# Attention and expert kernel: batch 1's projection and low parts moved ahead of the first scores

## Chip, core and metric

The kernel runs on one core of one Trainium2 chip. The metric is the time of the execution on the device in microseconds (us); lower is better. Engines: PE is TensorE, with its weight loads as PEld; DVE is VectorE, ACT is ScalarE, POOL is GpSimd, SP is SyncE, which issues nearly all transfers here.

## The reference

One layer on x of 32 batches x 256 tokens x 128 values, all in float32:

```python
x = x + attention(layernorm(x))   # 16 heads of 8 values
x = x + experts(layernorm(x))     # 8 experts of 512 hidden values, the best two of each token
# attention
Q, K, V = x @ W_Q.T, x @ W_K.T, x @ W_V.T          # per head
attn = Q @ K.T / sqrt(8) + slope[head] * min(k - q, 0)
attn = softmax(where(k <= q, attn, -inf))
out = (attn @ V) @ W_O.T
```

The change lies in the attention part alone.

## The kernel before, in words

The attention part goes through the batches in turns. `schedule` counts i from -3 to 35; turns -3 to 5 and the last ones are written out, those between run in a loop over two. Each turn i has two halves, h = 0 and 1, and every engine has its own `iteration(i, h, even)` with what it does in that half, in a fixed order written by hand. Semaphores tie the engines together. A batch passes through several turns. For batch n:

- normalised in turn n - 3, its transpose xnT made in the second half of that turn (L1083 on PE, L568 on ACT);
- **projected** in the first half of turn n - 2: `project` (L896 for the queries, L897 for the keys) writes Q and K into the PSUM bank X[1]. ACT copies their leading bits into hi (L548), DVE subtracts and writes the rest into lo (`low_parts`, L607);
- **written and read back**: SP writes hi twice and lo once (`write_roles`, L412, L413, L416; 256 KB each) into a DRAM image, and reads it back in the layout in which 8-value heads fill 128 partitions. The first set of reads, km and the dense queries (L396 and L389, four of 96 KB each), goes out in the second half of turn n - 2. The second set, qm and the dense keys (again L396 and L389), goes out in the first half of turn n - 1, ahead of the next batch's `write_roles`;
- **scores for the maxima** in turn n - 1: `for_max(u)`, u = 0, 1, 2, each with masks (L902 or L905) and two matmuls (L936) that read km. DVE takes the maxima (`maxima(g, u)`, L621), splits them (L628, L630), PE transposes them (L1035), ACT copies them (L544), SP sends that row into qm (L445);
- **scores for the exponentials** in turn n: `for_exp(u)`, L936 on qm, then the exponentials on ACT (L528), weighted values (L946, L949), output projection and the rest.

So turn -1 has the first scores at all: those for the maxima of batch 0. Turn 0 has `for_max` of batch 1 and `for_exp` of batch 0. Turn -1 is written out, and in it only `for_max`, the transposes of the maxima, and the projection of batch 1 exist on PE. PE's order in its first half is for_max(0), the maxima's transposes (in this half there are none yet), for_max(1), projection of batch 1, for_max(2). DVE's is maxima 0, normalise batch 2, maxima 1, low parts of batch 1, maxima 2, split.

`for_max(0)` of the first half waits until the first set of reads of that batch has landed (`s1_placed`). ACT's copy into hi waits until the image of the batch before it is written (`image_written`), as hi has one buffer. The image in DRAM has two, one for even and one for odd batches. `write_roles(n)` on SP waits for hi, then issues the two writes of it, waits for lo and issues the third; reads of batch n wait for all three to land. All these transfers are on SP's one queue. Behind the writes of batches 0 and 1 it also issues two small loads of constant rows each (L349, L352; 32 and 128 KB). The loads of x, four batches at a time (L328), are on the same queue, right behind the first set of reads. Ahead of turn -1, DVE clears the second key buffer (`clear_keys`, L758) and takes the statistics of batch 2 (L588, L592).

The second part of the kernel runs the experts; it starts when the attention and the routing of all batches are done.

Of the kernel before, what the change touches and what calls it, by code (L numbers as in the profile page):

```python
# [15 lines left out]
def build_program(nc, x_in, wq_in, wk_in, wv_in, wo_in, const_f32, const_bf16, const_dense, const_masked, ln_w_in, wg_in, bg_in, w1a_in, b1_in,  # L16
# [37 lines left out]
    with ctx:  # L54
# [3 lines left out]
        def sem(name):  # L58
            return ctx.enter_context(nc.semaphore(name))
# [45 lines left out]
        def wait(eng, semaphore, value):  # L105

            if not isinstance(value, int) or value > 0:
                eng.wait_ge(semaphore, value)

        with ExitStack() as part_a:  # L110
            def sba(name, shape, dt):
                return part_a.enter_context(nc.sbuf_tensor(name, shape, dt))
# [34 lines left out]
            ends = sba("ends", [1, 5, 2 * E], fp32)  # L147
# [82 lines left out]
            xnT_ready = sem("xnT_ready")  # L230
# [15 lines left out]
            lo_ready = sem("lo_ready")  # L246
# [13 lines left out]
            oT_ready = sem("oT_ready")  # L260
# [30 lines left out]
            def within(n):  # L291

                return not isinstance(n, int) or 0 <= n < NB

            def placed_by(n, par):

                return 64 * n + (64 if par else 128)
# [17 lines left out]
            def picks_at(i, even):  # L315

                return even and (not isinstance(i, int) or 4 <= i < LAST)

            def sends_at(i, even):

                return not even and (not isinstance(i, int) or 5 <= i < LAST)
# [260 lines left out]
            def _(dve):  # L582
# [50 lines left out]
                def weighted_values(i, t):  # L633

                    dve.wait_ge(oq_ps, 2 * i - 1 + t)

                    wait(dve, onT_ps, i - 1)
                    o = X[0][:, :].rearrange("p (h e) -> p h e", h=H)
                    nc.vector.reciprocal(rden[:, t, :], o[:, :, HD]).then_inc(rden_ready, 1)
                    dve.wait_ge(rden_ready, 2 * i - 1 + t)  # L640
                    tt(on[:, t, :, :], o[:, :, 0:HD], rden[:, t, :].unsqueeze(2).to_broadcast([P, H, HD]),
                       ALU.mult).then_inc(on_ready, 1)
# [58 lines left out]
                def pick_step(m, group2):  # L701

                    choice, r = divmod(m, 6)

                    if m == 0:
                        dve.wait_ge(lg_taken, group2 + 2)
                    else:
                        dve.wait_ge(picked, 12 * group2 + 2 * m)

                    def over_e(v):  # L710
                        return v.unsqueeze(2).to_broadcast([P, RT, E])
                    pref = preference.unsqueeze(1).to_broadcast([P, RT, E])
                    lg = rest if choice else logits
                    if r == 0:
                        done = reduce(first[:, choice, :], lg[:, :, :], AX.X, ALU.max)
                    elif r == 1:
                        if choice:
                            tt(gate[0][:, :], first[:, 1, :], first[:, 0, :], ALU.subtract).then_inc(gap_ready, 2)
                        done = tt(marks[:, :, :], lg[:, :, :], over_e(first[:, choice, :]), ALU.is_equal)
                    elif r == 2:  # L720
                        done = tt(marks[:, :, :], marks[:, :, :], pref, ALU.mult)
                    elif r == 3:
                        done = reduce(foremost[:, choice, :], marks[:, :, :], AX.X, ALU.max)
                    elif r == 4:
                        done = tt(top[:, choice, :, :], pref, over_e(foremost[:, choice, :]), ALU.is_equal)
                    elif choice == 0:
                        done = stt(rest[:, :, :], top[:, 0, :, :], -3e38, lg[:, :, :], ALU.mult, ALU.add)
                    else:
                        done = tt(chosen[:, :, :], top[:, 0, :, :], top[:, 1, :, :], ALU.add)
                    done.then_inc(picked, 2)  # L730
# [48 lines left out]
                def iteration(i, h, even):  # L779
                    g = 2 * i + 2 + h  # L780

                    def pick(*steps):

                        if h == 0 and sends_at(i, even):
                            for m in steps:
                                pick_step(m, i - 5)

                    if h == 0 and within(i - 2):
                        weighted_values(i - 1, 1)
                    if h == 1 and within(i - 1):  # L790
                        weighted_values(i, 0)
                    pick(0)
                    if within(i + 1):
                        maxima(g, 0)
                    pick(1, 2)
                    if h == 1:
                        if within(i - 2):
                            save_statistics(i, even)
                        if not isinstance(i, int) or i + 4 < NB:
                            if isinstance(i, int) and (i + 4) % XB == 0 and i >= 0:  # L800
                                dve.wait_ge(x_loaded[(i + 4) // XB], 16)
                            if isinstance(i, int) and i == STEADY - 1:
                                for m in range(3, NB // XB):
                                    dve.wait_ge(x_loaded[m], 16)
                            layer_stats(i + 4)

                    if h == 1 and picks_at(i, even):
                        scaled_rows(i)
                    if h == 0 and within(i + 3):
                        normalise(i + 3)  # L810
                    pick(3)
                    if within(i + 1):
                        maxima(g, 1)
                    pick(4)
                    if h == 0 and within(i + 2):
                        low_parts(i + 2)
                    if h == 1 and sends_at(i, even):
                        places_of_rows(i)
                    if h == 1 and picks_at(i, even):
                        rows_twice(i)  # L820
                    if h == 0 and within(i - 2):
                        add_attention(i)
                    pick(5, 6, 7)
                    if within(i + 1):
                        maxima(g, 2)
                        pick(8)
                        split_maxima(g)
                    else:
                        pick(8)
                    pick(9)  # L830

                    if h == 0 and within(i - 2):
                        second_stats(i)
                    pick(10, 11)
                    if h == 1 and picks_at(i, even):
                        take_logits(i - 4)
                    if isinstance(i, int):
                        start(i, h)
                schedule(dve, iteration)

                links = [0]
# [48 lines left out]
            def _(pe):  # L890
                pe.wait_ge(cf_loaded, 16)

                def project(par):

                    pe.wait_ge(wq_scaled, 1)
                    nc.tensor.matmul(X[1][:, 0:S], wq[:, :], xnT[:, par, :], start=True, stop=True)  # L896
                    nc.tensor.matmul(X[1][:, S:2 * S], wk[:, :], xnT[:, par, :], start=True, stop=True).then_inc(proj_ps, 1)  # L897
# [91 lines left out]
                def iteration(i, h, even):  # L989
                    par = 0 if even else 1  # L990
                    g_e = 2 * i + h
                    ends = isinstance(i, int)

                    def for_max(u):
                        if within(i + 1):
                            masks_for_max(i, h, u)
                            if u == 0 and h == 0:
                                if ends and i <= 0:
                                    pe.wait_ge(dense_set, 32)
                                    pe.wait_ge(rows_set[i + 1], 32)  # L1000
                                pe.wait_ge(s1_placed[1 - par], placed_by(i + 1, 1 - par))
                            scores(bank1, QUERIES, km, 1 - par, h, u, s1_ps)

                    def for_exp(u):
                        if within(i):
# [4 lines left out]
                                pe.wait_ge(max_placed[h], 16 * (i + 1))  # L1010
                            scores(bank2, KEYS, qm, par, h, u, s2_ps)

                    for_max(0)
                    if within(i - 1 + h):

# [20 lines left out]
                                                       parts[:, t, :, :, :].rearrange("p a g c -> p (a g c)").bitcast(fp32), ident)  # L1036
                        last.then_inc(maxT_ps, 1)
                    for_max(1)
                    if h == 0 and within(i + 2):

                        wait(pe, oT_ready, 2 * i)
                        if ends:
                            wait(pe, lo_ready, i + 2)
                        pe.wait_ge(xnT_ready, i + 3)
                        project(par)
                    if h == 1 and sends_at(i, even):

                        pe.wait_ge(oT_ready, cap(2 * i + 1, HALVES))
# [459 lines left out]
```

## Time and profile before

| | us |
|---|---|
| median of 3 runs | 1025.39 |
| lowest and highest run | 1020.77, 1026.69 |
| the profiled execution | 1023.83 |
| its span, first to last instruction | 1021.7 |
| PE busy | 909.6 (89% of the span) |
| DVE busy | 701.2 (69%) |
| ACT busy | 520.1 (51%) |
| POOL busy | 402.4 (39%) |
| mean granted clock of TensorE | 0.952 |

The profile is of one execution. Its times count from the first instruction. A row of the chain of waits or of the timeline has the start in us, the duration in us, and the instructions, merged where they follow each other. "DMA" with a tile in the chain is a transfer on the way, counted from the issue of the last of its kind to its landing. The granted clock is 1.00 at 2.4 GHz and 0.50 at 1.2 GHz.

### The profile page before, as it was taken

Reading aid. Unit: us, or ns where it says so; the run is one execution under the profiler, and the core shown is the slowest. Engines: PE = TensorE matmul, PEld = TensorE weight load, DVE = VectorE, ACT = ScalarE, POOL = GpSimd, SP = SyncE. Lnnn points to the kernel's source line nnn. Section 1 sums busy time; section 2 is a strip of 40 time slices with the busy share of each in tenths; the row PEclk is TensorE's granted clock in tenths of the full one; section 3 lists DMA queues with packets and bytes.
Section 4 is the critical chain, followed back from the end, with each engine's and each line's share of the span. In section 5 each row is a group of like instructions: output and inputs, shape, how many; then the busy total and the mean of one; then the engine's idle time right before and its main releaser. Section 6 shows DMA issues by size and latency. Waiting matters only on the chain.

```text
span 1021.7 us, 25287 instructions
## 1 busy us (share of the span) xinstructions
PE 909.6 (89%) x7110; PEld 697.8 (68%) x7111; DVE 701.2 (69%) x2047; ACT 520.1 (51%) x1052; POOL 402.4 (39%) x358
## 2 busy tenths in 40 slices
PE   1689999999999999999889971299999999999985
PEld 1456667666666676666567641188888888888884
DVE  4656878888888888888777746166666666666653
ACT  2255555555555555555545530155555555555553
POOL 3000121342243124313402335127766766666664
PEclk8799999999999999999989985599999999999998
DMA  6656656555555555556746342624344344344330
GB/s 180 164 159 183 191 158 171 159 172 152 164 168 159 148 164 170 163 145 169 207 141 178 99 136 100 230 43 62 44 57 63 47 56 63 47 59 56 38 40 6
DMA packets 115193, 125.31 MB, mean 123 GB/s; under 512 B 16436, under 2 KB 85812, under 8 KB 114740
## 3 DMA queue, kind: packets, MB, share of 16 engines
q1 hardware_dynamic: 90600, 107.64, 37.5%
q0 software_dynamic: 24544, 17.07, 12.0%
q8 instruction: 25, 0.41, 0.2%
q14 instruction: 24, 0.20, 0.1%
HBM read 77.19 MB, written 51.80 MB: 126 GB/s over the span
## 4 chain that ended last, share of the span: by engine, by line
PE 71%; issue 7%; DMA 7%; DVE 7%; POOL 3%; SPq 2%; ACT 2%; DVEq 1%; POOLq 0%; ACTq 0%
PE ab_ps L1385 18%; PE sc L936 12%; PE y_psb L1406 11%; PE x L946 5%; PE sc L902 5%; PE sc L905 4%; POOL expert_inputs L491 3%; PE x L949 2%; DMA dense<-roles 2%; PE x L1100 2%; PE x L1062 2%; DMA out_dram<-ys,result_now 2%; PE xt_ps L1395 2%; DVE negmax L621 2%; PE x L966 1%
## 5 line engine op out<-in xcount | busy, mean ns | idle before, releaser
L1256 POOL DMA_INDIRECT out_dram<-ys,result_now x142 | 227.2, 1600 | 149.1 <-DMA out_dram<-ys,result_now 57.9
L621 DVE TENSOR_REDUCE negmax<-sc 128x2 f32<-128x512 f32 (+1 forms) x384 | 245.8, 682 | 50.9 <-PE sc L936 47.0
L528 ACT ACTIVATE pk<-sc 128x512 f32<-128x512 f32 x384 | 209.0, 599 | 65.8 <-PE sc L936 60.0
L1385 PE MATMUL ab_ps<-xhl,w_now 128*128 128x512 f32 (+1 forms) x936 | 221.1, 384 | 8.2 <-DVE hT L1333 5.2
L1385 PEld LDWEIGHTS ab_ps<-xhl,w_now 128*128 128x128 f32 x936 | 163.3, 192 | 38.9 <-DVE w_now L1359 7.6
L1333 DVE SCALAR_TENSOR_TENSOR hT<-ab_ps,bias_now,sa 128x512 f32<-128x512 f32 (+1 forms) x156 | 109.3, 701 | 103.8 <-ACT sa L1302 75.3
L1302 ACT ACTIVATE sa<-ab_ps,bias_now 128x512 f32<-128x512 f32 (+1 forms) x156 | 100.8, 646 | 138.8 <-PE ab_ps L1385 135.9
L936 PE MATMUL sc<-km,dense 128*128 128x512 f32 x384 | 145.6, 460 | 24.6 <-DMA dense<-roles 24.6
L466 POOL TENSOR_SCALAR var_eps<-mean_var 128x2 f32<-128x2 f32 x32 | 6.1, 191 | 354.5 <-DVE mean_var L592 354.5
L936 PE MATMUL sc<-qm,dense 128*128 128x512 f32 x384 | 144.1, 456 | 0.0
L1406 PEld LDWEIGHTS y_psb<-w,hT 128*128 128x128 f32 x1136 | 132.7, 192 | 3.9 <-issue 1.3
L1406 PE MATMUL y_psb<-w,hT 128*128 x1136 | 133.5, 275 | 1.1 <-DVE hT L1333 1.1
L491 POOL DMA_INDIRECT expert_inputs<-xrows,slot_now x112 | 108.9, 973 | 56.7 <-issue 29.9
L534 ACT COPY oT<-x 128x512 f32<-128x512 f32 x64 | 37.5, 585 | 141.6 <-PE x L949 129.4
L905 PE MATMUL sc<-cb 128*128 128x256 bf16 x512 | 100.0, 275 | 1.2 <-DVE negmax L621 1.2
L936 PEld LDWEIGHTS sc<-km,dense 128*128 128x128 f32 x384 | 63.6, 195 | 37.2 <-issue 21.0
L946 PE MATMUL x<-pk,va 128*32 128x256 f32 x1024 | 81.2, 389 | 0.1
L902 PE MATMUL sc<-cb 128*128 128x512 bf16 x256 | 77.8, 386 | 0.0
L936 PEld LDWEIGHTS sc<-qm,dense 128*128 128x128 f32 x384 | 63.5, 192 | 10.9 <-issue 0.3
L905 PEld LDWEIGHTS sc<-cb 128*128 128x128 bf16 x512 | 45.0, 98 | 22.0 <-issue 15.4
L1292 ACT ACTIVATE w_now<-w,ln_w 128x1024 fp32r x39 | 44.5, 1142 | 22.9 <-issue 22.9
L1359 DVE SCALAR_TENSOR_TENSOR w_now<-w,ln_w,w_now 128x1024 fp32r<-128x1024 f32 x39 | 50.3, 1290 | 5.1 <-ACT w_now L1292 4.9
(141 smaller groups left out, 1134.5 us busy)
## 6 DMA issues: line engine op xcount, KB each, us to landing
dense<-roles SPq DMA_DIRECT2D x256, 96.0 KB
roles<-hi SPq DMA_DIRECT2D x64, 256.0 KB
km<-roles SPq DMA_DIRECT2D x128, 96.0 KB
qm<-roles SPq DMA_DIRECT2D x128, 96.0 KB
xg<-expert_inputs SPq DMA_DIRECT2D x32, 264.0 KB, 3.0
roles<-lo SPq DMA_DIRECT2D x32, 256.0 KB
out_dram<-xs SPq DMA_DIRECT2D x32, 128.0 KB, 2.9
w<-in_dram SPq DMA_DIRECT2D x16, 256.0 KB
```

The costliest lines, as they stand in the source:

```text
L491: nc.gpsimd.indirect_dma_start(xs_dram, bass.IndirectOffsetOnAxis(slots[:, choice, t:t + 1], 0), rows[:, t, choice, :], None).then_inc(sca ...
L528: nc.scalar.activation(out.rearrange("p g q -> p (g q)"), bank2(u, b), ACT.Exp).then_inc(exp_ready, 1)
L621: reduce(dst, src, AX.X, ALU.max, negate=True).then_inc(max_ready, 1)
L902: nc.tensor.matmul(bank, ident_bf, pattern, start=True, stop=False, skip_group_check=True)
L905: nc.tensor.matmul(diag, ident_bf, pattern[:, 0:2 * P], start=True, stop=False, skip_group_check=True)
L936: nc.tensor.matmul(bank_of(u, b), dense[:, par, p, w, b if u == 0 else u - 1, block], moving, start=False, stop=True, skip_group_check=Tru ...
L946: nc.tensor.matmul(X[1][32 * head:32 * head + 32, c * S:(c + 1) * S], va[:, par, 0, first_head + head, :], pk0[:, p, c, head, :], start=Tr ...
L1256: nc.gpsimd.indirect_dma_start(out_rows, bass.IndirectOffsetOnAxis(result_now[:, o, t:t + 1], 0), ys[:, o, t, :], None, bounds_check=TILES ...
L1302: nc.scalar.activation(sa[:, c % 2, 0:n[1] * P], ab_ps[c % 2][0][:, 0:n[1] * P], ACT.Silu, bias=bias_now[:, s, c:c + 1]).then_inc(silu_rea ...
L1333: stt(hT[:, s, c, 0:w], ab_ps[c % 2][1][:, 0:w], bias_now[:, s, FC + c:FC + c + 1], sa[:, c % 2, 0:w], ALU.add, ALU.mult).then_inc(h_ready, 1)
L1385: last_i = nc.tensor.matmul(ab_ps[c % 2][ab][:, 0:n[1] * P], w1_now[:, s, wpart, ab, c * P:(c + 1) * P], xhl[:, s, xpart, 0:n[1] * P], sta ...
L1406: last_i = nc.tensor.matmul(y_psb[o][:, t * D:(t + 1) * D], hT[:, o, c, t * P:(t + 1) * P], w2[:, bass.ds(e[0] * F + c * D, D)], start=c = ...
```

## The change

In turn -1 alone, and there in its first half, PE projects batch 1 ahead of for_max(0), and DVE makes the low parts of batch 1 ahead of the first maxima. The waits of both go with them. All other turns stay as they were, and the code of ACT, SP and POOL is untouched.

```diff
 # DVE, iteration(i, h, even)
                     if h == 1 and within(i - 1):
                         weighted_values(i, 0)
+                    ahead = isinstance(i, int) and i == -1
+                    if h == 0 and ahead:
+                        low_parts(i + 2)
                     pick(0)
                     if within(i + 1):
                         maxima(g, 0)
...
                     pick(4)
-                    if h == 0 and within(i + 2):
+                    if h == 0 and within(i + 2) and not ahead:
                         low_parts(i + 2)
 # PE, iteration(i, h, even)
+                    def project_next():
+
+                        wait(pe, oT_ready, 2 * i)
+                        if ends:
+                            wait(pe, lo_ready, i + 2)
+                        pe.wait_ge(xnT_ready, i + 3)
+                        project(par)
+                    ahead = ends and i == -1
+                    if h == 0 and ahead:
+                        project_next()
                     for_max(0)
...
                     for_max(1)
-                    if h == 0 and within(i + 2):
-
-                        wait(pe, oT_ready, 2 * i)
-                        if ends:
-                            wait(pe, lo_ready, i + 2)
-                        pe.wait_ge(xnT_ready, i + 3)
-                        project(par)
+                    if h == 0 and within(i + 2) and not ahead:
+
+                        project_next()
```

## Rows read from the trace of the kernel before

**Rows 1.** The page: its span and the chain's shares by engine.

```profile
span 1021.7 us, 25287 instructions
...
PE 71%; issue 7%; DMA 7%; DVE 7%; POOL 3%; SPq 2%; ACT 2%; DVEq 1%; POOLq 0%; ACTq 0%
```

**Rows 2.** The chain of waits, 7 to 45 us (start, duration, what).

```profile
13.10 2.75 DMA roles<-lo
...
24.57 1.19 PE sc L936 x2
...
27.07 0.85 PE x L896 x2
27.92 0.87 PE x L897 x2
...
29.61 0.38 SPq L412
...
30.62 2.72 DMA roles<-lo
...
33.49 0.30 SPq L396
...
36.31 5.86 DMA dense<-roles
...
42.30 1.19 PE sc L936 x2
```

**Rows 3.** The timeline, 0 to 70 us, all engines.

```profile
11.75 0.40 ACT L568 COPY xnT<-x 128x256 f32<-128x256 f32 x1
11.88 0.69 DVE L607 TENSOR_TENSOR lo<-x,hi 128x512 fp32r<-128x512 f32 x1 [1.41 <-ACT hi L548]
...
13.38 3.47 DVE L758 MEMSET km<- 128x4096 f32 x1 [0.80 <-issue]
...
17.33 0.25 DVE L592 BATCH_NORM_AGGREGATE mean_var<-stats 128x2 f32<-128x6 f32 x2
...
21.45 1.61 SPq L389 DMA_DIRECT2D dense<-roles  x4
...
32.21 0.36 ACT L544 CAST maxT<-x 16x256 fp32r<-16x256 f32 x1 [2.82 <-PE x L1035]
...
34.10 0.59 PE L902 MATMUL sc<-cb 128*128 128x512 bf16 x2
```

**Rows 4.** Stretches: window, length, busy of PE, PEld, DVE, ACT, POOL, clock, DMA share, GB/s.

```profile
16.00:19.20 3.20, 0.00 (x0) 0.00 (x0) 1.43 (x5) 0.00 (x0) 1.34 (x3) 0.50 0.52 104
...
24.50:28.30 3.80, 3.73 (x10) 2.72 (x11) 2.93 (x6) 0.00 (x0) 0.00 (x0) 0.50 0.74 176
28.30:29.60 1.30, 1.30 (x6) 0.70 (x3) 0.24 (x2) 0.58 (x1) 0.00 (x0) 0.56 0.08 28
29.60:33.40 3.80, 2.75 (x18) 1.84 (x18) 3.70 (x9) 0.39 (x2) 0.00 (x0) 1.00 0.71 241
```

**Rows 5.** The timeline of SP and of PE, 40 to 130 us.

```profile
54.11 1.55 SPq L396 DMA_DIRECT2D km<-roles  x4
...
60.18 1.22 PE L936 MATMUL sc<-km,dense 128*128 128x512 f32 x2 [2.67 <-DMA dense<-roles]
...
78.91 0.73 PE L936 MATMUL sc<-km,dense 128*128 128x512 f32 x2 [1.52 <-DMA dense<-roles]
```

**Rows 6.** SP's waits, 48 to 60 us (total, times, longest).

```profile
SPq L430 <- DMA roles<-lo: 4.0, 1, 4.0
```

**Rows 7.** PE's waits, 80 to 520 us (total, times, longest).

```profile
PE sc L936 <- DMA dense<-roles: 0.7, 1, 0.7
```

**Rows 8.** Stretches around turns 0 and 1, columns as in rows 4.

```profile
36.70:39.70 3.00, 0.00 (x0) 0.00 (x0) 0.00 (x0) 0.00 (x0) 0.00 (x0) 1.00 0.86 167
42.30:46.50 4.20, 4.20 (x12) 2.63 (x13) 1.80 (x4) 1.31 (x3) 0.00 (x0) 0.50 0.77 174
60.20:63.60 3.40, 3.40 (x30) 1.80 (x34) 1.80 (x4) 0.00 (x0) 0.00 (x0) 0.50 0.47 107
```

## The prediction

> **What bounds the kernel now.** I read the page first [rows 1]: the chain that ended last is TensorE (PE) for 71% of the 1021.7 us. The change touches one turn near the start, so I went on to the chain of waits in order of time [rows 2]. In its first 42 us it is not PE's work that counts but a loop through memory, once for each batch: projection, high parts (ScalarE), three writes to the DRAM image of the roles (SyncE, SP), their landing, eight reads of the roles, their landing, scores. For batch 0 the scores start at 24.57. Only behind the first scores does PE project batch 1 (the two L896 and L897 pairs, 0.85 + 0.87 us); hi follows, the writes are issued from 29.61 on, the last at 30.62, and land 2.72 us after that, the reads start at 33.49, the last is issued at 36.31 and lands 5.86 later, and at 42.30 PE starts turn 0. From 34.69 (the end of its last masks, L902 in [rows 3]) to 42.30 PE stands still: 7.6 us. So turn 0 starts when batch 1's roles are read, and nothing else is near.
>
> Later turns have the same loop with a smaller wait: turn 1 starts at 60.18 after 2.7 us and turn 2 at 78.91 after 1.5 [rows 5]. Each of those loops begins with a projection inside the turn before it, so they move with turn 0. In the 440 us from 80 on, PE waits for the roles once, 0.7 us [rows 7]. What turn 0 gains at its start should therefore stay in the end time.
>
> **The change part by part.** *The projection moves in front.* It needs xnT of batch 1 (copied at 11.75, 0.40 us long) and the lo of batch 0 (11.88 + 0.69 = 12.57) [rows 3]. It takes as long as in its old place, 1.7 us, so from 12.6 to about 14.5, and the masks of the first scores go behind it. Both are hidden by PE's wait up to 24.57; without that cover they would cost 1.7 us and more. Four matmuls go away between the second and third scores of the turn, 1.7 us; this shortens the turn to about 33.0 and is worth nothing directly, as the wait for the reads swallows it.
>
> *The high parts.* ScalarE's copy into hi still waits until batch 0's image is written, at 13.10 + 2.75 = 15.85 [rows 2]; ScalarE has nothing else then. hi is ready at about 16.5.
>
> *The low parts.* VectorE clears the second key buffer from 13.38 for 3.47 us and closes batch 2's statistics at 17.58 [rows 3]. Then it subtracts, 0.69 us, to 18.3. Behind it in VectorE's queue stand the first maxima, which can't start before PE's scores at 24.57: the new wait costs nothing, with 6 us to spare. POOL's work on batch 2 starts from the statistics, ahead of the subtraction, and doesn't move.
>
> *SP's queue.* Nothing is reordered there, and this limits the gain. SP issues batch 0's second set of reads (qm and dense keys) until 21.45 + 1.61 = 23.06 [rows 3] and only then comes to the writes of batch 1. Before, it stood there for hi until 29.6. Now hi and lo have long been there, so the three writes go out at 23.1, 23.5 and 24.1: 6.5 us earlier. The two small loads of constant rows (160 KB) follow and hold up nobody.
>
> *When the writes land.* This is the uncertain term. In an empty queue they land 2.75 us after the last begins (2.72 the second time) [rows 2]: 24.1 + 2.75 = 26.85, a gain of 33.34 - 26.85 = 6.5 us. But the queue isn't empty at 23.1. It holds what is left of batch 0's first reads, four batches of x and the second reads: the DMA engines' share is 0.74 from 24.5 to 28.3 and 0.08 after it [rows 4]. That is 2.8 us of all engines from 24.5 on. The writes with the constant rows took 0.71 x 3.8 = 2.7, of which 768 of 928 KB, 2.3 us, are the writes'. If the idle quarter of the engines is used, all is moved by 24.5 + 2.8 + 2.3 = 29.6. If the engine that is last with the reads is also last with the writes, by 28.3 + 2.75 = 31.05. A landing counts only when the slowest engine is through, so I take a value near the second, 30.6. The gain is 33.34 - 30.6 = 2.7 us.
>
> The Trainium skill (DMA: Bandwidth & Descriptors, Queues, rings and completion order) says that each DMA engine takes the descriptors of one ring in order. By it the writes land at up to 31.05 and the change gives 2.3 us; by the row of the empty queue it would give 6.5. That rule speaks against this change.
>
> *The reads of batch 1.* From their first issue to turn 0 they take 42.30 - 33.49 = 8.8 us. What follows them in the queue (maxima row, four batches of x, second reads) is the same after the change. Batch 2's took 60.18 - 54.11 = 6.1 [rows 5]; I keep 8.8, as it is this transfer's own, and 6.1 as an end. SP's next wait, for the maxima row, doesn't bind: it is ready at 32.57 now [rows 3], about 1.7 earlier then, and SP gets there at about 34.
>
> *TensorE's clock.* In PE's wait the granted clock was 1.00 from 36.7 to 39.7, and 0.50 (1.2 GHz) for the first 4.2 us of turn 0 [rows 8]. After the change the wait is 39.6 - 33.0 = 6.6 us instead of 7.6. Before, the clock was still up 5.0 us after the last matmul and down at 7.6; 6.6 is nearer to the latter, so I expect it to fall again and count nothing. The other end is 4.2 / 2 = 2.1 us more gain.
>
> **Sum.** Everything but the landing of the writes is zero: -2.7 us. The profiled execution took 1023.83 (span 1021.7 and 2.1 around it), which would become 1021.1. The median of the three runs is 1025.39, 1.6 above; against that, **1022.7**.
>
> **Rivals.** 1. *The writes overtake* (chance 0.10). They share the engines with the reads ahead of them and land at about 26.9; turn 0 starts at 35.8, 1025.4 - 6.5 = 1018.9, and 1016.8 if the clock also stays up through the wait of 2.8 us that is left. For: 26% of the engines' time is free from 24.5 to 28.3. Against: everything in the queue was issued earlier.
>
> 2. *The clock pays more than the queue* (0.17). Before turn 1 (60.18) PE waits 2.7 us, and just then the clock falls and is 0.50 for 3.4 us of full work [rows 8], which costs 1.7. The fall there follows a wait of 2.7 us, while in the wait before turn 0 the clock stayed up for 5.0; so it needn't come: 1025.4 - 2.7 - 1.7 = 1021.0. With the 2.1 of turn 0 as well it would be 1018.9. Against: the shift could as well bring a fall into the wait before turn 2.
> The Trainium skill (TensorE: Matmul & The Clock Gate, Wait — 56ns, not 53.3ns?) says that the number of slow matmuls changes from run to run of one kernel; by it this term would come and go between executions, which no run here shows yet.
>
> 3. *A late straggler* (0.10). The writes of batch 2, in an empty queue, kept SP waiting for 4.0 us [rows 6], against 2.75. Such a tail behind the reads puts the landing at 28.3 + 4.0 = 32.3 and more, and leaves about 1: 1024.4.
>
> 4. *Slower* (0.08). Writes between reads could go at the reads' pace. Its place is the queue from 24.5 on, and it decides if the writes land behind 33.34, where they landed before. The writes and constant rows are 241 GB/s x 3.8 us = 0.92 MB. At the 176 GB/s of the window before [rows 4] they take 5.2 us and end at 33.5: no gain. At the 104 GB/s while the first reads got going they take 8.8, end at 37.1, and turn 0 starts 3.7 late: 1029.1. Against: that window has its idle start in it.
>
> That the change does nothing it says is nearly excluded: xnT, lo and the buffers are free at 12.6.
>
> **How the numbers follow.** The forecast (0.55) is 1022.7, its own range 1020.5 to 1025. To hold 8 in 10 against rivals 1 to 4, with the 8.8 that may be 6.1 and runs that differ by up to 5.9 us, I give **1017.0 to 1027.0**. About 0.5% (5.1 us) is what a measurement of this kernel can tell from no change. Over 0.5% faster, under 1020.3, are rival 1 and rival 2 with both stretches, and a few lucky cases of the forecast: 0.20. Over 0.5% slower, above 1030.5, is the far end of rival 4 with the scatter of the runs on top: 0.05. Within: 0.75.
>
> **What would show it.** Right: the pairs L896 and L897 of batch 1 at about 12.6 and none in turn -1; L548 at 16, L607 at 17.6; the writes issued at 23.1 to 24.5 with no wait of SP for hi; the first reads of batch 1 at about 30.8; turn 0 at about 39.6; turn 1's wait still near 2.7 and all later turns 2.7 earlier. Wrong: reads before 28 (rival 1) or after 33.5 (rival 4); a granted clock of 1.00 throughout the first work of turn 0 or turn 1 (rival 2); a wait in turns 1 or 2 that has grown by what turn 0 gained, which would say that another loop, not this one, sets the start of the steady turns.

## The result and the profile after

The changed kernel took 1022.35 us, the median of 12 runs (1019.2 to 1026.69); the kernel before took 1026.95 beside it (12 runs). The ratio is 0.9957, 95% interval 0.9944 to 0.997. A second set of runs on another occasion (experiment e2) gave 0.9969, 0.995 to 0.9988. So the two sets put the change at 4.4 and 3.2 us, both under 0.5%; their intervals together reach from 1.2 to 5.8 us. The profiled execution took 1022.92, its span is 1020.8.

Line numbers of PE in the new kernel are shifted: L899 and L900 are the projection (L896 and L897 before), L939 the scores (L936), L905 and L908 the masks (L902 and L905). The timeline of the changed kernel, 10 to 39 us:

```profile
12.63 1.22 PE L899 MATMUL x<-xnT,wq 128*128 128x256 f32 x2 [0.97 <-DVE lo L607]
...
15.93 0.58 ACT L548 CAST hi<-x 128x512 fp32r<-128x512 f32 x1 [3.80 <-DMA roles<-lo]
...
17.50 0.66 DVE L607 TENSOR_TENSOR lo<-x,hi 128x512 fp32r<-128x512 f32 x1
...
23.29 0.38 SPq L412 DMA_DIRECT2D roles<-hi  x1
```

The projection stands at 12.63, hi at 15.93, lo at 17.50, and SP issues the first write at 23.29 in place of 29.61 [rows 2]. Its chain of waits from there to turn 0:

```profile
24.30 7.94 DMA roles<-lo
32.38 0.30 SPq L396
...
35.21 3.77 DMA dense<-roles
39.11 1.19 PE sc L939 x2
```

The writes that went out 6.3 us earlier land only 1.1 us earlier: 24.30 + 7.94 = 32.24 against 33.34 [rows 2]. The reads behind them take 39.11 - 32.38 = 6.7 us and not 8.8. Turn 0 starts 3.2 us earlier, 39.11 against 42.30. The next two turns, in PE's timeline:

```profile
58.34 0.93 PE L939 MATMUL sc<-km,dense 128*128 128x512 f32 x2 [3.18 <-DMA dense<-roles]
...
77.26 0.72 PE L939 MATMUL sc<-km,dense 128*128 128x512 f32 x2 [1.74 <-DMA dense<-roles]
```

Before, they started at 60.18 and 78.91 [rows 5]. In this pair of profiles turn 1 is 1.8 and turn 2 1.65 earlier. SP's only long wait from 20 to 40 us is now for the landing, where it had stood for hi:

```profile
SPq L430 <- DMA roles<-lo: 6.8, 1, 6.8
```

The stretches of the changed kernel (columns as in rows 4) show the queue in that wait, and TensorE's clock in turns 0 and 1:

```profile
24.90:28.30 3.40, 3.35 (x10) 1.95 (x11) 2.54 (x6) 0.00 (x0) 0.00 (x0) 1.00 0.91 217
28.30:30.90 2.60, 1.55 (x10) 0.93 (x10) 2.50 (x6) 0.05 (x1) 0.00 (x0) 1.00 0.81 277
30.90:32.20 1.30, 1.30 (x11) 1.08 (x10) 1.19 (x4) 0.50 (x2) 0.00 (x0) 1.00 0.16 54
...
39.10:43.00 3.90, 3.89 (x11) 2.41 (x12) 1.80 (x4) 1.31 (x3) 0.00 (x0) 0.50 0.82 204
43.00:45.80 2.80, 2.80 (x10) 1.89 (x9) 1.29 (x2) 0.45 (x1) 0.00 (x0) 0.64 0.37 97
...
59.00:62.30 3.30, 3.30 (x36) 1.60 (x35) 1.74 (x4) 0.25 (x1) 0.00 (x0) 0.53 0.66 198
```

From 24.9 to 28.3 the DMA engines are at 0.91 where they were at 0.74 [rows 4]: the writes do use the free part. They are nearly done by 30.9. Then, for 1.3 us, the share is 0.16, two or three of 16 engines, part of them already on the constant rows behind the writes, and SP waits for the last packets of the writes. (The clock column of this trace can't be trusted ahead of 28 us: it reads 1.00 from 24.9 on, but the first scores, at 24.95, take 1.19 us for the pair, as they did at 0.50 before.)

### The profile page after: what moved, and what is told of

It is laid out like the page before. It is cut to its first block, busy times and chain, and to the rows that moved or that the text cites. A ratio compares the mean times of both kernels' runs of the same rounds, so it can differ in the third digit from the quotient of the medians.

```text
span 1020.8 us, 25287 instructions
## 1 busy us (share of the span) xinstructions
PE 912.7 (89%) x7110; PEld 699.1 (68%) x7111; DVE 701.5 (69%) x2047; ACT 520.1 (51%) x1052; POOL 402.6 (39%) x358
## 4 chain that ended last, share of the span: by engine, by line
PE 68%; issue 8%; DVE 7%; DMA 7%; POOL 4%; SPq 3%; ACT 2%; DVEq 1%; POOLq 0%; ACTq 0%
PE ab_ps L1394 18%; PE y_psb L1415 11%; PE sc L939 11%; PE x L949 5%; PE sc L905 4%; PE sc L908 3%; POOL expert_inputs L491 3%; PE x L952 2%; PE x L1109 2%; DMA roles<-lo 2%; DVE negmax L621 2%; PE x L1071 2%; DMA out_dram<-ys,result_now 2%; PE xt_ps L1404 2%; PE x L969 2%
## 5 line engine op out<-in xcount | busy, mean ns | idle before, releaser
L939 PE MATMUL sc<-km,dense 128*128 128x512 f32 x384 | 146.1, 462 | 20.5 <-DMA dense<-roles 20.5
L939 PE MATMUL sc<-qm,dense 128*128 128x512 f32 x384 | 144.1, 456 | 0.0
L534 ACT COPY oT<-x 128x512 f32<-128x512 f32 x64 | 37.5, 585 | 144.0 <-PE x L952 131.8
L908 PE MATMUL sc<-cb 128*128 128x256 bf16 x512 | 100.0, 275 | 1.0 <-DVE negmax L621 0.7
L939 PEld LDWEIGHTS sc<-km,dense 128*128 128x128 f32 x384 | 63.9, 195 | 32.8 <-issue 16.8
L905 PE MATMUL sc<-cb 128*128 128x512 bf16 x256 | 78.3, 388 | 0.0
L939 PEld LDWEIGHTS sc<-qm,dense 128*128 128x128 f32 x384 | 63.5, 192 | 10.9 <-issue 0.5
L908 PEld LDWEIGHTS sc<-cb 128*128 128x128 bf16 x512 | 44.9, 98 | 22.3 <-issue 15.9
```

The lines of the kernel that those rows point to most:

```text
L905: nc.tensor.matmul(bank, ident_bf, pattern, start=True, stop=False, skip_group_check=True)
L908: nc.tensor.matmul(diag, ident_bf, pattern[:, 0:2 * P], start=True, stop=False, skip_group_check=True)
L939: nc.tensor.matmul(bank_of(u, b), dense[:, par, p, w, b if u == 0 else u - 1, block], moving, start=False, stop=True, skip_group_check=Tru ...
```

## The experiments

Two theories at the start. A: turn 0 starts when the roles of batch 1 have passed SP's queue, and the gain is what turn 0 gains. B: what moves the time is where TensorE's clock falls in turns 0 and 1. A third, C, came with them: the queue is full from 16 us on, and issuing earlier buys little. Each ratio is to the kernel before, timed beside it; the times in us are the landing of batch 1's writes and the start of each turn, from one profile each:

| kernel | writes land | turn 0 | turn 1 | turn 2 | ratio to before (95%) |
|---|---|---|---|---|---|
| before | 33.3 | 42.30 | 60.18 | 78.91 | |
| e1 before again | 33.7 | 41.67 | 60.61 | 80.44 | 0.9993 (0.9975 to 1.0011) |
| changed | 32.2 | 39.11 | 58.34 | 77.26 | 0.9957 (0.9944 to 0.997) |
| e2 changed again | 32.2 | 39.32 | 57.25 | 77.16 | 0.9969 (0.995 to 0.9988) |
| e3 projection alone | 32.7 | 39.97 | 58.26 | 77.54 | 0.9977 (0.9956 to 0.9997) |
| e4 writes first | 28.0 | 41.12 | 60.13 | 78.88 | 0.9987 (0.9969 to 1.0005) |
| e5 low parts alone | 33.9 | 41.94 | 59.72 | 79.49 | 0.9993 (0.9977 to 1.0009) |
| e6 x later | 30.4 | 37.50 | 55.88 | 75.33 | 0.9951 (0.9934 to 0.9969) |
| e7 two turns | 32.2 | 38.80 | 56.24 | 73.90 | 0.9948 (0.9928 to 0.9969) |
| e8 filled | 32.3 | 39.37 | 55.63 | 71.96 | 0.9912 (0.9892 to 0.9933) |
| e9 one dense transfer | 30.8 | 38.66 | 59.68 | 79.96 | 1.0097 (1.008 to 1.0113) |
| e10 before, filled | 33.5 | 42.60 | 60.22 | 76.29 | 0.9971 (0.9954 to 0.9988) |
| e11 all together | | 37.49 | 54.24 | 70.57 | 0.9934 (0.9917 to 0.9952) |
| e12 all, one dense transfer | 29.8 | 37.87 | 56.16 | 74.83 | 1.0071 (1.0047 to 1.0096) |

**e1, e2: both kernels again.** No edit.

> The kernel before, unchanged, as a control and for a second profile of it. Ratio 1.000, within 0.002. If the queue sets turn 0 (theory A), turn 0 starts at 42.3 within 0.7 us again and turn 1 at 60.2 within 1.5. If what moves the runs is where TensorE's clock falls (theory B), turn 0 starts at the same time but turn 1 or 2 differs by 1 to 3 us from the first profile.

> The changed kernel, unchanged, for a second profile and a second ratio. Theory A: ratio 0.9957 within 0.0015, turn 0 at 39.1 within 0.7 us, the writes of batch 1 landing at about 32.2 again behind one late engine. Theory B: turn 0 at 39.1 but turn 1 not at 58.3, by a clock that falls at another point.

Turn 0 is repeatable to 0.7 us, and the writes of the changed kernel land at 32.2 again. Turns 1 and 2 of one kernel differ by up to 1.5 us between executions. So theory A holds for turn 0, and something with the size of theory B rides on top. In e2 the clock was back at 1.00 earlier in turn 0 than in the first profile of the changed kernel, which had it at 0.50 to 43.0 and at 0.64 behind it, and turn 1 came 1.1 us earlier:

```profile
39.30:43.00 3.70, 3.68 (x12) 2.27 (x13) 1.80 (x4) 1.15 (x3) 0.00 (x0) 0.58 0.82 196
```

The profiles also show how little one pair of them says here: spans of 1021.7 and 1020.8 differ by 0.9, while the medians differ by 4.6.

**e3, e5: one half each.**

```diff
 # e3: DVE as before, PE as changed
-                    if h == 0 and ahead:
-                        low_parts(i + 2)
...
-                    if h == 0 and within(i + 2) and not ahead:
+                    if h == 0 and within(i + 2):
                         low_parts(i + 2)
 # e5: PE as before, DVE as changed
-                    if h == 0 and ahead:
-                        project_next()
...
-                    if h == 0 and within(i + 2) and not ahead:
+                    if h == 0 and within(i + 2):
                         project_next()
```

> Only the projection moves ahead; the low parts stay behind the second maxima. hi is written at 23.3 as in the changed kernel, lo is made at about 28.8 and its write issued at about 29.6. Theory A: that write lands in an empty queue 2.0 to 2.7 us later, at 31.7 to 32.3, so turn 0 starts at 38.7 to 39.4 and the ratio is that of the whole change, 0.996. If the low parts' move is what counts, turn 0 starts at 41 or later and the ratio is 0.998 or more.

> Only VectorE's low parts move ahead of the first maxima; the projection stays behind the second scores. The maxima of turn -1 then wait for hi at about 29.4 and end some 4.5 us later, at about 41. Theory A: the writes are issued at 29.6 as before, turn 0 starts at 42.3 within 0.8, and the ratio is 0.999 to 1.003. If VectorE's order is what counts, turn 0 is at 45 or later and the ratio is 1.003 or more.

With the projection alone, lo is made late (its write is issued at 29.07), but hi's two writes are out at 23.3, and turn 0 is at 39.97: 2.3 of the 3.2 us. Both came later than expected: lo's write landed 3.67 us after its issue, at 32.7 and not at 31.7 to 32.3, and turn 0 stands past the 38.7 to 39.4. The ratio, 0.9977, can't be told from the whole change's. With the low parts alone there is no gain, and no loss either: the maxima of turn -1 end late and PE's wait before turn 0 shrinks from 7.6 to 2.3, in which it all fits:

```profile
41.94 0.71 PE L939 MATMUL sc<-km,dense 128*128 128x512 f32 x2 [2.30 <-DMA dense<-roles]
```

That row also shows the clock: the pair takes 0.71 and not 1.19.

**e4: the writes ahead of the second reads.**

```diff
+                    early = isinstance(i, int) and i == -1
+                    if h == 0 and early:
+                        write_roles(i + 2, par)
                     if h == 0 and within(i + 1):
                         sp.wait_ge(image_written, 48 * (i + 2))
...
-                    if h == 0 and within(i + 2):
+                    if h == 0 and within(i + 2) and not early:
                         write_roles(i + 2, par)
```

> The changed kernel, and on SP in turn -1 the writes of batch 1 (with hi and lo long ready) are issued ahead of batch 0's second reads. Theory A: they are issued at 19.8 to 21.4, land at about 27, behind the first reads and x; batch 1's first reads are issued from about 27 and queue behind the second reads of batch 0; turn 0 starts at 34 to 37 and the ratio is 0.990 to 0.994. Theory B: turn 0 earlier, but the ratio within 0.001 of 0.9957. If the queue as a whole is full from 16 us on (theory C), turn 0 doesn't start before 38.

This is the run that taught most. Its chain:

```profile
20.88 7.12 DMA roles<-lo
28.15 0.30 SPq L396
...
30.98 10.01 DMA dense<-roles
41.12 1.19 PE sc L942 x2
```

The writes land at 28.0, 4.2 us earlier than in the changed kernel and 1 us later than expected. But the reads of batch 1, issued from 28.15, stand behind batch 0's second reads, and the last takes 10.01 us. Turn 0 is 2 us later than in the changed kernel, where theory A had expected 34 to 37 and a ratio of 0.990 to 0.994; the ratio 0.9987 matches the later start. The engines' share in the two stretches was

```profile
28.10:31.40 3.30, 3.12 (x12) 1.56 (x11) 3.20 (x8) 0.36 (x1) 0.00 (x0) 1.00 0.87 181
31.40:41.10 9.70, 2.11 (x14) 1.31 (x13) 3.83 (x11) 0.76 (x2) 0.90 (x2) 0.78 0.86 159
```

so the engines were 0.86 to 0.87 busy throughout, at 159 to 181 GB/s. Theory C, which had named a start behind 38, has its point here: little is left free in the queue, and what gains is the order in it.

**e6: less in the queue.** The load of x for batches 4 to 7 goes out one turn later, with the next load.

```diff
-                    if h == 1 and 1 <= i + 3 < NB // XB:
+                    if h == 1 and i == -1:
+                        load_x(XB, XB, x_loaded[1])
+                    if h == 1 and 2 <= i + 3 < NB // XB:
                         load_x((i + 3) * XB, XB, x_loaded[i + 3])
```

> The changed kernel with the load of batches 4 to 7 (512 packets of 1 KB in the queue ahead of the second reads and the writes) moved behind batch 1's first reads. Theory A, each DMA engine takes SP's transfers in order: the writes of batch 1 land 1.0 to 2.5 us earlier, at 29.8 to 31.2, turn 0 starts at 36.6 to 38.2 and the ratio is 0.9945 to 0.996. If the reads of the roles alone hold the late engines (theory C), the writes land within 0.6 us of 32.2 and the ratio stays at 0.997.

Taking 512 KB from ahead of the writes brings their landing 1.8 us forward:

```profile
23.78 6.62 DMA roles<-lo
30.54 0.30 SPq L398
```

Turn 0 starts at 37.50 and the reads take 7.0 us, as in e2 (6.7 in the first profile of the changed kernel). Of the 1.8 us, 0.5 is SP's own, which comes to the writes earlier (23.78 against 24.30). The rest is queue, inside what theory A expected. A queue that shared its engines between the transfers would gain from the missing 512 KB too, so this run alone doesn't show that they are taken in order.

**e7: the same move in turn 0 as well.**

```diff
-                    ahead = isinstance(i, int) and i == -1
+                    ahead = isinstance(i, int) and i in (-1, 0)
...
-                    ahead = ends and i == -1
+                    ahead = ends and i in (-1, 0)
```

> The same move in turn 0 too: batch 2 is projected ahead of turn 0's first scores, in PE's wait, and its low parts made ahead of turn 0's maxima. Theory A: SP issues batch 2's writes as soon as it has sent the second maxima row, at about 43.8 and not at 46.2; turn 0 starts at 39.1, turn 1 at 55.5 to 57.0 in place of 57.3 to 58.3, and the ratio is 0.994 to 0.9955. Theory B (the clock): ratio within 0.001 of 0.997, as the gain is lost to a lower clock in turn 0.

Turn 1 starts at 56.24, without a wait, and turn 2 is 3.4 us earlier than in the changed kernel. The ratio is 0.9948, as expected, and its interval overlaps the changed kernel's. But in turn 0 the low parts are no longer free. DVE stood for hi while maxima were there to be taken:

```profile
43.16 0.69 DVE L607 TENSOR_TENSOR lo<-x,hi 128x512 fp32r<-128x512 f32 x1 [7.81 <-ACT hi L548]
43.76 1.28 DVE L621 TENSOR_REDUCE negmax<-sc 128x4 f32<-128x512 f32 x2
```

**e8, e10: TensorE kept at work in the waits.** Matmuls of no use, overwritten later, stand ahead of the first scores of turns 0 and 1, in the changed kernel (e8) and in the one before (e10).

```diff
+                    if ends and h == 0 and i in (0, 1):
+                        if i == 0:
+                            pe.wait_ge(lo_ready, 2)
+                        else:
+                            pe.wait_ge(oT_ready, 1)
+                        for _ in range(24 if i == 0 else 10):
+                            nc.tensor.matmul(X[1][:, :], ident_bf, causal, start=True, stop=True)
                     for_max(0)
```

> The changed kernel with 24 matmuls of no use ahead of turn 0's first scores and 10 ahead of turn 1's, so that TensorE works through its two waits. Their results are overwritten. If the low clock at the start of turns 0 and 1 costs what the rows say (2.1 and 1.7 us), turn 0 starts at 39.1 to 39.4, turn 1 about 2 us earlier than 58.3, turn 2 about 3.5 earlier, and the ratio is 0.993 to 0.995. If the next transfers swallow it, the waits grow by as much and the ratio is 0.9965 to 0.998.

> The kernel before with the same 24 and 10 matmuls of no use ahead of turns 0 and 1. Theory A: the move's 3 us and the clock's gain add up, so turn 0 starts at 42.3 and the ratio is 0.003 above that of the changed kernel with them (0.9912), 0.994 within 0.002. If the fill gains by other means, such as the phase of the clock in later turns, the ratio is within 0.001 of 0.9912.

In e8 the clock stays up through both turns:

```profile
39.40:43.00 3.60, 3.60 (x19) 2.65 (x20) 3.03 (x6) 1.53 (x4) 0.00 (x0) 1.00 0.83 181
55.70:59.00 3.30, 3.30 (x43) 2.02 (x43) 1.80 (x4) 0.92 (x2) 0.00 (x0) 1.00 0.57 151
```

Turn 0 starts where it did (39.37), turn 1 2.7 and turn 2 5.3 us before the changed kernel's. The ratio is 0.9912, the lowest of all, with an interval that overlaps those of e7 and e11. The gain is larger than expected. For turn 0 the changed kernel shows why: its clock was low for 5.9 us, up to 45.0, and not for 4.2 as in the trace before. In turn 1 the rows don't give it all: from its start to that of turn 2 pass 16.3 us in e8 and 16.1 in e10, against 18.9 in the changed kernel and 18.7 in the one before, where a clock of 0.50 for 3.4 us makes 1.7. What the other 0.9 us are wasn't tried. In e10 the 24 matmuls left 2.67 us of the longer wait open, the first pair of scores still took 0.71 us, and then the clock fell, to a mean of 0.66 over the first 3.8 us of turn 0:

```profile
42.70:46.50 3.80, 3.80 (x14) 2.58 (x15) 2.58 (x6) 1.31 (x3) 0.00 (x0) 0.66 0.80 162
60.30:63.60 3.30, 3.30 (x43) 2.03 (x43) 1.80 (x4) 0.94 (x2) 0.00 (x0) 1.00 0.47 114
```

So e10 isn't a clean removal of the clock's cost, and its 0.9971 isn't a clean sum; neither 0.992 to 0.996, expected by theory A, nor the 0.9912 of the rival came out. What it does show is turn 0 at 42.60: the fill doesn't move it, the move of the projection does (3.2 us).

**e9, e12: one transfer of 96 partitions.** The roles get another order of partitions, the same for all tiles, so that the dense ones come back in one transfer; those with a mask then have rows four partitions apart.

```diff
 # placed_by: what the reads' semaphore counts
-                return 64 * n + (64 if par else 128)
+                return 40 * n + (40 if par else 80)
...
 # read_dense: one transfer in place of four
-                    for g in range(NG):
-                        first = g * ROLES // NG
-                        sp.dma_start(dense[first:first + ROLES // NG, par, :, w, :, :].rearrange("r p c s -> r p (c s)").bitcast(fp32),
-                                     rows_of(w, par)[g]).then_inc(placed, 16)
+                    sp.dma_start(dense[0:ROLES, par, :, w, :, :].rearrange("r p c s -> r p (c s)").bitcast(fp32),
+                                 image[par, 3 * w:3 * w + 3, :, :].rearrange("b r (p x) -> (b r) p x", p=2)).then_inc(placed, 16)
...
 # read_masked
-                        first = g * ROLES // NG
-                        sp.dma_start(buf[first:first + ROLES // NG, par, :, g, :, :].rearrange("r p c s -> r p (c s)").bitcast(fp32),
+                        sp.dma_start(buf[g:ROLES:NG, par, :, g, :, :].rearrange("r p c s -> r p (c s)").bitcast(fp32),
```

> The changed kernel with the roles in another order of partitions, so that the dense roles come back in one transfer of 96 partitions in place of four of 24. Theory A, the reads are slow because a transfer of 24 partitions is spread over 12 of the 16 DMA engines: each dense set then goes over all 16, the four issues of 0.37 us become one, the writes of batch 1 land 1 us or more before 32.2, the first reads take 5 to 6 us in place of 6.7, turn 0 starts at 35.5 to 37.5, and the waits before turns 1 and 2 shrink by 1 us or more each; ratio 0.990 to 0.994. If the rate of the reads is that of memory and not of the number of engines, turn 0 starts at 38 or later and the ratio is 0.996.

> The same, with the dense roles read in one transfer of 96 partitions. Theory A: turn 0 at 35 to 36, no wait for the roles before turn 2, ratio 0.983 to 0.987. Rival: the reads' rate is memory's, and the ratio is within 0.001 of the kernel without it.

Missed on the other side, 1% slower. The four transfers with spaced partitions take SP 3.37 us to issue, where four of adjacent partitions took 1.55:

```profile
15.98 3.37 SPq L393 DMA_DIRECT2D km<-roles  x4
19.39 0.62 SPq L387 DMA_DIRECT2D dense<-roles  x1
```

One dense issue of 0.62 in place of 1.61 doesn't pay for that. The loop of each turn got longer, and PE waited for the roles in the steady turns too, which hadn't been so [rows 7]:

```profile
PE sc L936 <- DMA dense<-roles: 8.3, 14, 2.3
```

One part of theory A's expectation did come out: the writes of batch 1 landed at 30.8, 1.5 us ahead of the changed kernel's, though they were issued 1.7 us later:

```profile
25.96 4.80 DMA roles<-lo
```

That fits dense reads that are spread over all engines and leave none of them behind, but as the writes also came later behind the same reads, it isn't a clean test. Whether 16 engines would read faster than those in use stays open, as SP's issuing became the limit. e12 has the same fault, at 1.0071.

**e11: the parts together.** Projection ahead in turns -1 and 0, low parts ahead in turn -1 alone (after e7), x as in e6, 16 and 10 matmuls of no use. Those of turn 0 go to the other bank, X[0].

```diff
-                    ahead = ends and i == -1
+                    ahead = ends and i in (-1, 0)
                     if h == 0 and ahead:
                         project_next()
...
+                        for _ in range(16 if i == 0 else 10):
+                            nc.tensor.matmul(X[i][:, :], ident_bf, causal, start=True, stop=True)
```

> Together: projection ahead in turns -1 and 0, low parts ahead in turn -1 only, x of batches 4 to 7 behind batch 1's first reads, and matmuls of no use in the waits (16 and 10). Theory A: turn 0 at 37.5, the writes of batch 2 issued at about 42 and turn 1 at 53 to 54, ratio 0.986 to 0.990. Rival: the wait before turn 2 takes up what turn 1 gains, and the ratio is 0.990 or more.

The turns start as expected, 37.49, 54.24 and 70.57, the earliest of all. The profiled execution, 1014.35, was the fastest of its six (median 1018.09), while e8's, 1013.87, stood near its median of 1014.14. The ratio, 0.9934, is not the 0.986 to 0.990 expected and isn't better than e8's 0.9912; the two intervals overlap. By turn 2 it is 1.4 us ahead of e8. Where that goes in the 950 us behind it wasn't tried. In turn 0 PE never waited: the matmuls of no use ran up to the masks at 37.25, so the fill itself may hold turn 0 here.

## Why the prediction was right, and where it was wrong

The forecast of 1022.7 and "within 0.5%" held (1022.35), but the close hit is in part luck. The forecast was 2.7 us under a median of 1025.39, a ratio of 0.9974; the kernel before stood at 1026.95 in the set of 12, so the measured difference is 4.6, and 0.9974 lies just outside that interval (0.9944 to 0.997), though inside e2's. Three of its terms didn't come out at their size.

- *The loop through memory sets turn 0, and later turns follow*: right. e3, e4, e5 and e6 move turn 0 between 37.5 and 41.9, and the ratios follow in order, though neighbours overlap. The projection, hi, lo and the queue of SP stood where they were expected, within 0.4 us, and POOL and DVE lost nothing in turn -1.
- *The writes land at 30.6*: this step failed. They land at 32.24 and 32.15. The prediction took a point between the balanced end (29.6) and the engine that is last with everything (31.05). The real landing lies past both, behind the 1.3 us in which the writes' last packets pass at a share of 0.16. The term gave 1.1 and not 2.7 us. Rival 3 had named such a straggler, behind the same queue, and put it at 32.3.
- *The reads take 8.8 us*: they took 6.7, which gives 2.1 us that the sum had at zero; the row of batch 2, 6.1, was the better guide. It is no accident of one execution. In e1, e5 and e10, where the projection is late as before, they take 7.9, 8.0 and 9.0 (from SP's first issue, at 33.81, 33.99 and 33.60). In e2, e3, e6 and e7, where it is early, 7.0, 7.1, 7.0 and 6.5. Why an earlier projection makes these reads shorter wasn't settled. One candidate is the constant rows (160 KB, ten packets of 16 KB) that SP issues behind the writes. In before, e1, e5 and e10 their last issue is 1.9 us ahead of the first read, in e3 3.0 and in the other early ones 5.9 to 7.3. In the packets of the traces, the last of the ten ends 1.6 to 2.0 us behind SP's first read issue in those four, and 0.9 to 1.1 us behind it in the changed kernel, e2, e3, e6, e7 and e8. Fewer packets start in the first 2 us of the reads, 94 to 118 against 122 to 133; in the kernel before and in the changed one:

```profile
DMA packets 94, 0.18 MB, mean 90 GB/s; under 512 B 20, under 2 KB 20, under 8 KB 92
DMA packets 122, 0.23 MB, mean 116 GB/s; under 512 B 23, under 2 KB 23, under 8 KB 120
```

That could carry 0.5 to 1 us of the difference; no run moved these rows alone, and the cause stays open.
- *The two errors cancel*: 1.1 + 2.1 = 3.2 us at turn 0, forecast 2.7. The total is within the range for a partly wrong reason, which is luck.
- *The clock counts nothing* (rival 2 at the side): the clock did fall before turn 0 again, after a wait of 5.8 us, and again as turn 1 began, where the first pair took 0.93 us. It was low for longer in turn 0 than before, 5.9 us against 4.2. By turn 1 only 1.8 of the 3.2 us were left in this execution, 3.4 in e2's when both are held against e1. So single executions of one kernel stand 1 to 1.5 us apart at turns 1 and 2, and the sum could leave it out. Its price was too low, though: 2.1 + 1.7 was forecast, and e8 gained 5.3 us by turn 2.
- *Slower* (rival 4): the queue moved 217 GB/s while writes and reads ran together and 277 behind that, not 104. A slowing of this kind did come where the writes went to the front (e4), and there it is the reads that pay.

The writes landed at 32.2, far from the 26.85 of the empty queue and 1.2 us past the 31.05 that the prediction had worked out, and at 30.4 when 512 KB ahead of them were gone (e6). With the rule of the Trainium skill (DMA: Bandwidth & Descriptors, Queues, rings and completion order), that one ring's descriptors are taken in order, the traces agree in the main.

The first pair of turn 1 took 0.93 us in one execution of the changed kernel and 1.22 in the other. That agrees with what the prediction cites of the Trainium skill (TensorE: Matmul & The Clock Gate, where it stands in the section What's actually happening): the number of slow matmuls changes from run to run of one kernel.

Where reads of 24 partitions are nearly all that is in the queue, the DMA engines' share is 0.74 [rows 4], and 0.80 in this stretch of the kernel before:

```profile
35.00:39.00 4.00, 0.00 (x0) 0.00 (x0) 1.56 (x5) 0.00 (x0) 0.03 (x1) 1.00 0.80 147
```

The Trainium skill (DMA: Bandwidth & Descriptors, Why a DMA increments its semaphore by 16 and not by 1) says that a transfer is spread over the largest number of engines, up to 16, that divides the slowest dimension of both its sides. For 24 partitions that makes 12 of 16, and these shares agree with it as far as they go.

The share of 0.74 was read in the prediction as free room for the writes. By the traces it was used, the share rising to 0.91, and the writes still landed late. That fits room on some engines only, with the writes, which go to all, waiting for the others; no trace here names the engine of a packet.

## What to carry to other kernels

When an issue moves earlier into a queue that is busy, its gain is bounded by when the queue is through with what stands ahead, not by how early it is issued: here 6.3 us of earlier issue gave 1.1 us of earlier landing. A transfer pulled ahead of others pushes them back (e4), so look at which of them is awaited first; taking a load out of the way (e6) was worth more than issuing ahead of it. And where the matrix engine waits a few microseconds at a time, look at the clock behind the wait before the wait itself: filling two waits on top of the change brought about as much as the change itself or more (0.9912 against 0.9957 and 0.9969), and without the change, where one wait was filled only in part, 0.9971 (e10).

## What was not expected of the hardware

- Four transfers whose SBUF rows are four partitions apart took SP 3.37 us to issue, four with adjacent ones 1.55 (e9).
- Reads of the same size took 6.5 to 7.1 us in the kernels whose projection is early and 7.9 to 9.0 in those where it is late. The one difference found is how close the 16 KB packets of the constant rows are ahead of them.
- A granted clock of 1.00 through turns 0 and 1 brought turn 2 5.3 us forward (e8). Half of the time at 0.50 is 3.8 us in the trace before [rows 8] and 4.7 us in the changed kernel's (5.9 and 3.4 us).
